# Routed units of 128 rows instead of 256, paired where they can be, with a new placing of the passes

## The edit

A unit is 128 rows. In all but the last two blocks of a group an entry of the table is a pair of units (256 rows of one expert, as before); the last two blocks have four entries of 128 rows, which take the experts' odd units and, where there are fewer of these, pairs cut in two. A group of 2,048 tokens then has 10 blocks instead of 12, one of 4,096 has 18 instead of 20; there are 76 routed blocks instead of 88, and 108 in all instead of 120. The table takes more steps on VectorE. `START`, `STORE_AT` and `SENDS` are placed anew.

```diff
-UT = 2
-UNIT = UT * P
-UNITS = BT // UT
+UNIT = P
+PAIR = 2 * UNIT
+PAIRS = BLOCK // PAIR
+UNITS = BLOCK // UNIT
...
-START = ((-12, -8, -4, 0), (10, 18, 26, 34), (49, 63, 75, 87), (112, 124, 136, 148), (186, 193, 201, 209), (217, 224, 231, 238))
+START = ((-12, -8, -4, 0), (8, 15, 22, 29), (50, 62, 74, 86), (98, 110, 122, 134), (163, 168, 176, 184), (191, 196, 201, 208))
...
-STORE_AT = ((196, 203, 222, 226), (230, 234, 240, 246))
-SENDS = (... ("f", 1, 0), ("f", 1, 1), ("f", 1, 2), ("g", 2, 0), ("f", 1, 3), ("g", 2, 1), ("g", 2, 2), ...
+STORE_AT = ((178, 186, 202, 204), (206, 210, 214, 220))
+SENDS = (... ("f", 1, 0), ("f", 1, 1), ("f", 1, 2), ("f", 1, 3), ("g", 2, 0), ("g", 2, 1), ("g", 2, 2), ...
                                    # from here on as before:
         ("f", 2, 0), ("g", 2, 3), ("f", 2, 1), ("f", 2, 2), ("g", 3, 0), ("f", 2, 3), ("g", 3, 1), ("g", 3, 2), ("f", 3, 0),
         ("g", 3, 3), ("f", 3, 1), ("f", 3, 2), ("f", 3, 3), ("g", 4, 0), ... ("g", 4, 3), ("g", 5, 0), ... ("g", 5, 3))
...
+    ODD_BLOCKS = experts // UNITS
+    NP = [b * PAIRS for b in NB]
+    LONE = ODD_BLOCKS * UNITS
+    ALONE = [(b - ODD_BLOCKS) * PAIRS for b in NB]
...
-        def unit_of(n, h):
-            return first_unit[BLOCKS[n][1]] + BLOCKS[n][2] * UNITS + h
+        def entries(n):
+            _, j, i = BLOCKS[n]
+            pure = NB[j] - ODD_BLOCKS
+            if i < pure:
+                return [first_entry[j] + i * PAIRS + h for h in range(PAIRS)]
+            return [first_entry[j] + ALONE[j] + (i - pure) * UNITS + h for h in range(UNITS)]
...
-                    for h in range(UNITS):
-                        row = look_up(sp, rtab, unit_of(n, h), XROWS - UNIT)
-                        sp.dma_start_transpose(xT[:, slot, :, h * UNIT:(h + 1) * UNIT], xbuf[bass.ds(row, UNIT), :])\
+                    own = entries(n)
+                    span = BLOCK // len(own)
+                    for h, at in enumerate(own):
+                        row = look_up(sp, rtab, at, XROWS - PAIR)
+                        sp.dma_start_transpose(xT[:, slot, :, h * span:(h + 1) * span], xbuf[bass.ds(row, span), :])\
                             .then_inc(block_in[slot], 16)
...
-                es = [look_up(act, etab, unit_of(n, h), SH) for h in range(UNITS)] if routed(n) else [SH]
+                es = [look_up(act, etab, at, SH) for at in entries(n)] if routed(n) else [SH]
```

More of the change, by code:

```diff
@@ L61 @@
 BIAS_AT = -10
-STORE_AT = ((196, 203, 222, 226), (230, 234, 240, 246))
-SENDS = (("f", 0, 0), ("f", 0, 1), ("f", 0, 2), ("f", 0, 3), ("f", 1, 0), ("f", 1, 1), ("f", 1, 2), ("g", 2, 0), ("f", 1, 3),
[3 rows of a table removed]
+STORE_AT = ((178, 186, 202, 204), (206, 210, 214, 220))
+SENDS = (("f", 0, 0), ("f", 0, 1), ("f", 0, 2), ("f", 0, 3), ("f", 1, 0), ("f", 1, 1), ("f", 1, 2),
[4 rows of a table added]
 def macaron_block(nc, x, wq, wk, wv, wo, gate_w, gate_b, w1, b1, w2, b2, ws1, bs1, ws2, bs2, out):
@@ L89, in macaron_block @@
     NB = [-(-r // UNITS) for r in RT]
-    SPARE = [b * UNITS - r for b, r in zip(NB, RT)]
-    base, first_unit, rows = [], [], 0
+    ODD_BLOCKS = experts // UNITS
+    NP = [b * PAIRS for b in NB]
+    LONE = ODD_BLOCKS * UNITS
+    ALONE = [(b - ODD_BLOCKS) * PAIRS for b in NB]
+    base, first_entry, rows = [], [], 0
     for j in range(len(GROUPS)):
         base.append(rows)
-        first_unit.append(sum(NB[:j]) * UNITS)
-        rows += experts * CAP[j] + UNIT
+        first_entry.append(sum(ALONE[:j]) + j * LONE)
+        rows += experts * CAP[j] + PAIR
     SHARED_ROWS = rows
     XROWS = SHARED_ROWS + 4 * PER_GROUP * CHUNK
-    NU = sum(NB) * UNITS
-    RTM = max(RT)
+    NU = sum(ALONE) + len(GROUPS) * LONE
+    NPM = max(NP)
+    RTM = NPM + LONE
     BLOCKS = []
@@ L151, in macaron_block @@
         ecap = {cap: sb(f"ecap{cap}", [P, experts]) for cap in sorted(set(CAP))}
-        tri = sb("tri", [1, experts, experts])
-        nidx = sb("nidx", [1, RTM])
-        zero = sb("zero", [P, UT, 2 * P], BF16)
+        tri = sb("tri", [P, experts, experts])
+        nidx = sb("nidx", [1, NPM])
+        lidx = sb("lidx", [1, LONE])
+        second = sb("second", [1, LONE // 2, 2])
+        zero = sb("zero", [P, 2, 2 * P], BF16)
         xT = sb("xT", [P, RING, 2, BLOCK], BF16)
@@ L187, in macaron_block @@
         pos = sb("pos", [P, PER_GROUP, K2])
-        posge = sb("posge", [P, PER_GROUP * K2, experts])
+        posge = sb("posge", [P, PER_GROUP * K2, 2 * experts])
         shift = sb("shift", [P, PER_GROUP * K2])
-        hop = sb("hop", [P, experts])
+        hop = sb("hop", [P, experts, 2])
+        bounds = sb("bounds", [P, experts, 2])
         gix = sb("gix", [P, chunks, K2], I32)
@@ L214, in macaron_block @@
         cnt_i = sb("cnt_i", [P, experts], I32)
[L215 to L218, removed]
+        nb_i = sb("nb_i", [P, 2, experts], I32)
+        nb = sb("nb", [P, 2, experts])
+        cumm = sb("cumm", [P, 2, experts, experts])
+        more = sb("more", [1, experts])
+        odds = sb("odds", [P, experts])
+        span = sb("span", [P, experts])
+        rowe = sb("rowe", [1, RTM])
+        rowh = sb("rowh", [1, LONE // 2, 2])
+        cum = sb("cum", [P, 2, experts])
         le = sb("le", [1, RTM, experts])
@@ L309, in opens_group @@
             return n < TOTAL and routed(n) and BLOCKS[n][2] == 0
-        def unit_of(n, h):
-            return first_unit[BLOCKS[n][1]] + BLOCKS[n][2] * UNITS + h
+        def entries(n):
[4 more added lines that the diff above has]
+            return [first_entry[j] + ALONE[j] + (i - pure) * UNITS + h for h in range(UNITS)]
         def landed(n):
-            return sum(16 * (UNITS if routed(m) else 1) for m in range(n % RING, n + 1, RING))
+            return sum(16 * (len(entries(m)) if routed(m) else 1) for m in range(n % RING, n + 1, RING))
         def stores_until(r, slot):
@@ L406, in pad_slots @@
                 for e in range(experts):
-                    row = look_up(sp, padrow[:, j, :], e, XROWS - UNIT)
-                    sp.dma_start(xbuf[bass.ds(row, UNIT), :].rearrange("(p j) d -> p j d", j=UT), zero[:, :, :])\
+                    row = look_up(sp, padrow[:, j, :], e, XROWS - PAIR)
+                    sp.dma_start(xbuf[bass.ds(row, UNIT), :], zero[:, 0, :])\
                         .then_inc(padded, 16)
@@ L450, in parts @@
                                 row = base[j] + experts * CAP[j]
-                                sp.dma_start(xbuf[row:row + UNIT, :].rearrange("(p j) d -> p j d", j=UT), zero[:, :, :])\
+                                sp.dma_start(xbuf[row:row + PAIR, :].rearrange("(p j) d -> p j d", j=2), zero[:, :, :])\
                                     .then_inc(zero_ready, 16)
@@ L503, in _ @@
             pool.memset(zero[:, :, :], 0.0).then_inc(const_ready, 1)
-            put(pool.memset(etab[:, :], SH))
             put(pool.memset(mask[:, :], 1.0))
@@ L507, in _ @@
             put(pool.memset(sel[:, :, :], 0.0))
-            put(pool.iota(nidx[:, :], [[1, RTM]], base=0, channel_multiplier=0, allow_small_or_imprecise_dtypes=True))
-            for j in range(len(GROUPS)):
-                put(pool.memset(rtab[:, first_unit[j]:first_unit[j] + NB[j] * UNITS], base[j] + experts * CAP[j]))
+            put(pool.iota(nidx[:, :], [[1, NPM]], base=0, channel_multiplier=0, allow_small_or_imprecise_dtypes=True))
+            put(pool.iota(lidx[:, :], [[-1, LONE]], base=LONE - 1, channel_multiplier=0, allow_small_or_imprecise_dtypes=True))
+            put(pool.iota(second[:, :, :], [[0, LONE // 2], [UNIT, 2]], base=0, channel_multiplier=0,
+                          allow_small_or_imprecise_dtypes=True))
             settle()
@@ L642, in expert_of @@
                     return [SH]
-                return [look_up(pe, etab, unit_of(n, h), SH) for h in range(UNITS)]
+                return [look_up(pe, etab, at, SH) for at in entries(n)]
             def at_expert(weights, e, cols):
@@ L989, in table @@
                 L, s0, nch = GROUPS[j]
-                rt = RT[j]
+                np_, rt = NP[j], NP[j] + LONE
                 start = ecap[CAP[j]]
-                rows = slice(first_unit[j] + SPARE[j], first_unit[j] + SPARE[j] + rt)
                 if j == 0:
@@ L1002, in table @@
                 step(dve.tensor_scalar(padrow[:, j, :], padf[:, :], float(base[j]), None, ALU.add))
-                step(dve.tensor_scalar(nb_i[:, :], cnt_i[:, :], UNIT.bit_length() - 1, None, ALU.arith_shift_right))
+                step(dve.tensor_scalar(nb_i[:, 0, :], cnt_i[:, :], PAIR.bit_length() - 1, None, ALU.arith_shift_right))
+                step(dve.tensor_scalar(nb_i[:, 1, :], cnt_i[:, :], UNIT.bit_length() - 1, None, ALU.arith_shift_right))
                 settle()
-                step(dve.tensor_copy(nb[:, :], nb_i[:, :]))
+                step(dve.tensor_copy(nb[:, :, :], nb_i[:, :, :]))
@@ L1006, in table @@
                 settle()
```

(63 more changed lines are left out.)

## The program it belongs to

```python
def _L0_ffn_ref(x, ...):                    # E, K, HID = 8, 2, 512
    logits = xf @ gate_w + gate_b
    top_w, top_i = jax.lax.top_k(logits, K)
    gw = jax.nn.softmax(top_w, axis=-1)
    combine = (gw[:, :, None] * jax.nn.one_hot(top_i, E)).sum(axis=1)
    for e in range(E):
        h = gelu(xf @ w1[e] + b1[e])
        out = out + combine[:, e:e + 1] * (h @ w2[e] + b2[e])
    shared = gelu(xf @ ws1 + bs1) @ ws2 + bs2
    return out + shared

x = x + 0.5 * _L0_ffn_ref(layernorm(x), ...)
x = x + _L0_attn_ref(layernorm(x), ...)     # 16 heads of width 8, softmax over a Gram of features
x = x + 0.5 * _L0_ffn_ref(layernorm(x), ...)
```

## The kernel as it stood

| | |
|---|---|
| time, median of 3 runs | 896.84 us (894.21 to 900.23) |
| profiled execution: time, span | 896.83 us, 895.1 us |
| TensorE busy | 810.6 us, 91% |
| VectorE busy | 686.2 us, 77% |
| ScalarE busy | 546.6 us, 61% |
| GpSimd busy | 540.4 us, 60% |
| scatters, GpSimd L530 | x256, 1,039 ns each |
| gathers, GpSimd L544 | x256, 1,038 ns each |
| gelus, ScalarE L800 | x832, 520 ns each |
| mean granted TensorE clock | 0.969 |

### Profiler output for the unedited kernel

The page is one execution under the profiler, slowest core; times in us unless marked ns, Lnnn a source line. Parts: engine busy times, 40 slices in busy tenths (PEclk is TensorE's granted clock), DMA queues, the critical chain, the costliest instruction groups (busy, mean ns, idle before and its releaser), DMA issues.

```text
span 895.1 us, 29025 instructions
## 1 busy us (share of the span) xinstructions
PE 810.6 (91%) x9547; PEld 716.5 (80%) x9578; DVE 686.2 (77%) x2142; ACT 546.6 (61%) x1256; POOL 540.4 (60%) x543
## 2 busy tenths in 40 slices
PE   2558899999999899999998999988999999999995
PEld 2346589999999898989766789888898898998774
DVE  6875987877876978788689799887876656666885
ACT  3545568668665867666644577755767665666441
POOL 3577715557774767342677753763070777777775
PEclk9968999999999999999999999999999999999998
DMA  7945425567756644535353435553445667895542
GB/s 222 287 125 133 127 59 131 134 159 172 160 132 149 137 116 93 142 79 119 101 123 110 115 77 125 117 125 92 91 129 134 139 154 153 182 180 145 139 121 86
DMA packets 232793, 118.89 MB, mean 133 GB/s; under 512 B 141583, under 2 KB 223310, under 8 KB 232654
## 3 DMA queue, kind: packets, MB, share of 16 engines
q1 hardware_dynamic: 216270, 83.44, 39.3%
q0 software_dynamic: 16384, 33.59, 15.7%
HBM read 25.99 MB, written 59.51 MB: 96 GB/s over the span
## 4 chain that ended last, share of the span: by engine, by line
PE 64%; DVE 14%; ACT 8%; issue 6%; POOL 5%; DMA 2%; SPq 1%; ACTq 0%; POOLq 0%; DVEq 0%
PE yps L682 9%; PE yps L683 8%; PE yps L684 8%; PE hps L660 8%; PE hps L661 8%; PE hps L659 8%; ACT xn L764 3%; PE c L627 3%; PE c L594 3%; POOL yg L544 3%; DVE gl L1113 3%; ACT g L800 3%; PE yps L674 2%; POOL slots_in L530 2%; PE c L621 2%
## 5 line engine op out<-in xcount | busy, mean ns | idle before, releaser
L800 ACT ACTIVATE g<-hps,b1t 128x256 f32<-128x256 f32 (+1 forms) x832 | 350.3, 520 | 118.6 <-PE hps L661 116.5
L530 POOL DMA_INDIRECT slots_in<-xhl,idx x256 | 265.9, 1039 | 255.0 <-DVE idx L974 144.0
L1113 DVE TENSOR_TENSOR gl<-g 128x512 bf16<-128x512 f32 x480 | 315.5, 692 | 110.4 <-ACT g L800 98.0
L682 PE MATMUL yps<-w2h,g 128*128 (+1 forms) x1920 | 333.1, 221 | 2.4 <-DVE gl L1113 2.3
L684 PE MATMUL yps<-w2h,gl 128*128 (+1 forms) x1920 | 332.6, 221 | 0.0
L683 PE MATMUL yps<-w2l,g 128*128 (+1 forms) x1920 | 332.6, 221 | 0.0
L544 POOL DMA_INDIRECT yg<-slots_out,gix x256 | 265.7, 1038 | 90.6 <-issue 77.4
L660 PE MATMUL hps<-xT,w1h 128*128 128x256 bf16 (+1 forms) x832 | 245.3, 295 | 2.2 <-issue 0.5
L661 PE MATMUL hps<-xT,w1l 128*128 128x256 bf16 (+1 forms) x832 | 245.3, 295 | 0.0
L659 PE MATMUL hps<-xT,w1h 128*128 128x256 bf16 (+1 forms) x801 | 233.0, 291 | 3.8 <-issue 1.9
L682 PEld LDWEIGHTS yps<-w2h,g 128*128 128x128 bf16 x1920 | 189.6, 99 | 8.2 <-DVE gl L1113 3.8
(11 more groups left out here) (140 smaller groups left out, 679.3 us busy)
## 6 DMA issues: line engine op xcount, KB each, us to landing
slots_out<-yout SPq DMA_DIRECT2D x88, 256.0 KB
slots_in<-xhl SPq DMA_DIRECT2D x16, 512.0 KB
slots_in<-zero SPq DMA_DIRECT2D x54, 128.0 KB
X<-in_L_attn_x_dram SPq DMA_DIRECT2D x8, 512.0 KB, 4.9
wst<-in_L_ffn_w_dram SPq DMA_DIRECT2D x16, 256.0 KB, 4.6
slots_in<-xhl,idx POOLq DMA_INDIRECT x256
yg<-slots_out,gix POOLq DMA_INDIRECT x256
out_dram<-X SPq DMA_DIRECT2D x32, 128.0 KB
```

Source lines behind the costliest of these rows:

```text
L530: pool.indirect_dma_start(xbuf[:, :], bass.IndirectOffsetOnAxis(idx[:, f % 2, a:a + 1], 0), xhl[:, f % 2, a % TILES, :], None).then_inc(sc ...
L682: pe.matmul(bank[:, t, :], gh, at_expert(w2h, e, cols), start=False, stop=False)
L800: last = act.activation(g32[:, n % 2, j, own], hps[j][:, own], ACT.Gelu, bias=b1t[:, bass.ds(e * HC + j, 1)])
L1113: dve.tensor_tensor(gl[:, g, j, :], g32[:, g, j, :], top_half(g32[:, g, j, :]), ALU.subtract).then_inc(lo_done, 1)
```

## Expected

TensorE, 91% busy, was taken to bound most of the kernel, GpSimd's scatters and gathers the end. Chunk 7's second scatter near 682 us, or 10 less, plus about 203 gave 885 or 875; predicted 882, range 858 to 904.

## Measured

The edit cost 4.6% of the run time.

The changed kernel takes 937.03 us (median of 4 runs, 934.79 to 939.47), against 895.92 us for the kernel before: ratio 1.0458, 95% interval 1.0428 to 1.0488. It is 41 us slower, though it runs 12 fewer blocks.

What follows compares the result with a forecast made beforehand.

Steps and rivals of the forecast that it cites:

- seven blocks fewer ahead of GpSimd's last scatter: Half block 168 becomes 154 for chunk 7's second scatter: 38 us earlier, which alone would give an end at 857 us.
- VectorE's waits for gathers, 28 us: VectorE, then TensorE, wait 15 to 20 us at chunk 4's combine and 10 to 15 at chunk 5's; scatter near 682.
- 12 blocks fewer at 5.49 us are 66 us: TensorE streaming saved by cutting blocks from 120 to 108, at the price of a routed block without attention; not all returned.
- The mixed blocks stream the same columns, perhaps 1 us a block on ScalarE: Blocks with four entries: same columns in more instructions, 16 gelus instead of 8 on ScalarE, perhaps 1 us a block.
- Chunk 4's gather stands behind a scatter: On GpSimd, behind chunk 2's second scatter; gather ends some 42 us after half block 94, VectorE there after about 14.
- at worst 45: VectorE regains nothing between its two waits, so the ends of all passes slip by 45 us or more.
- The slower way that the forecast named, 910 us: Passes slip 45 us or more, last combine adds 5: 910 us; slower by over 1% had chance 0.17.
- From chunk 7's second scatter to the end it is 203 us: End of kernel: no gather is removed, so GpSimd alone needs about 203 us from that scatter's start.
- the 20.3 of the forecast: GpSimd's time for a scatter or gather of one chunk, about 20.3 us.

## Afterwards

### Why the prediction was wrong

The forecast was 882 us (858 to 904), faster; the measured time is 937.03 us, 4.6% slower than 895.92.

**The main cause.** The new places bring the last group's blocks forward but leave two gathers behind scatters in GpSimd's order. The scatter of chunk 2's second pass starts at 436.0 us and takes about 22 us, chunk 4's gather follows at 457.7, and VectorE, due for chunk 4 since 447.6, stands 21.4 us; for chunk 5 it stands again, 8.7 us. Behind it TensorE runs out of work: it is busy for 37 us less than before between 450 and 560 us, and has a mean granted clock of 0.81 there instead of 1.00. With nothing changed but the places of these two gathers in GpSimd's order the kernel took 903.06 us: 34 of the 41 us.

**The second cause.** A mixed block, with four experts, costs 3.0 us more than one with two, of the same columns. Put into the kernel before, in 12 blocks, that alone took it from 896.14 to 931.89 us. In the changed kernel with two experts of 256 rows in each mixed block, which sends half of their rows through the wrong expert, the time was 923.22 us, 14 us less; with the two gathers moved as well it was 894.28 us, 43 us less.

**The step that failed.** The forecast took it that seven blocks fewer ahead of GpSimd's last scatter, that of chunk 7's second pass, bring it 38 us earlier, less only VectorE's waits for gathers, 28 us: 692.2 - 38 + 28 = 682 us. It started at 727.5. Of the 45 us in between, 28 were the gain that did not come: with both causes taken away the scatter started at 682.4 us, not at 654, so the shorter plan was worth 10 us there and not 38. The mixed blocks, left out of that sum, were 11 us (693.2 with the gathers moved, 682.4 with both), and VectorE's waits 6 us more than forecast (727.5 to 693.2 is 34).

Step by step:

- *12 blocks fewer at 5.49 us are 66 us, and 38 of them count ahead of the scatter.* The count and the price of a block of pairs are right (5.5 us between starts in the changed kernel). The gain was not: the sum took the places of the work as if only blocks stood between them.
- *The mixed blocks stream the same columns, perhaps 1 us a block on ScalarE.* On ScalarE it was 1.3 us a block, and TensorE did not wait for it. The price lies on TensorE, where the forecast had nothing: 3.0 us a block. In the trace the mixed block has 16 address operations instead of 8 for the 16 matmuls of one line of `down`, and matmuls 0.10 to 0.12 us apart where they were 0.055; with such blocks put into the kernel before TensorE stood 9.6 us more for its own instructions over the 12. Eight such blocks lie ahead of the scatter, 24 us at that price, of which 11 to 12 showed there in the changed kernel.
- *Chunk 4's gather stands behind a scatter, VectorE waits for it and again for chunk 5's; 28 us, at worst 45.* The mechanism was right, and its size nearly: 32.4 us of VectorE's waiting, 34 us of the kernel's time. The slower way that the forecast named, 910 us, rested on these waits alone and fell short too.
- *From chunk 7's second scatter to the end it is 203 us.* Right for the changed kernel: 206 us. It is not fixed, though: the run with both causes gone had 210 us, and the kernel before with four experts in 12 blocks 214, though neither has another gather. A chunk's scatter takes 21.0 to 21.3 us by the rows of before, not the 20.3 of the forecast.
- *The table* was told as more steps and left out of the sum. It takes VectorE 11.0 instead of 7.0 us for a group of four chunks, and 8.5 to 8.9 instead of 5.3 to 5.4 us for one of two. Most of the new steps work on a few numbers (1 x 8 or 128 x 8 values) and take 0.15 to 0.25 us each in the trace. The Trainium skill (VectorE: DVE Perf Modes, section "The TRN2 errata — SBUF-src ops pay a fixed extra latency per instruction") says that operations that read SBUF pay a fixed extra latency per instruction and not a constant factor; these rows agree with it, with 0.15 us for 8 values and 0.69 us for 512. One table now shares its half block with the start of chunk 4's softmax, and TensorE stood 11.0 us for that; for the softmax (`prob`) it had stood 5.5 us in all before, and 20.0 us after.

Where the 28 us went is read from the trace and not shown by a run. In the run with both causes gone 24 of them were lost by chunk 4's second scatter, at 534.0 us. Ahead of it TensorE stood 14.1 us for split activations up to 430 us (2.3 us in the whole kernel before), where VectorE had stood 10.2 us for gathers of the first second passes, and 11.2 us for `prob` behind the longer table. No run took these waits away alone, so this part stays open.

The removed blocks also had a use as cover. With the new units nearly at the old places the kernel took 969.57 us: TensorE stood 36.4 us for the rows of three groups that had not been loaded yet, where it had stood 1.2 us for such rows. So the blocks that the change removes had covered the time in which GpSimd scattered the next group's last chunk. The changed kernel, with its new places, shows none of those waits and has the ones for gathers instead.

### What to carry to other kernels

Before counting removed work of the busiest engine as gain, look at what it covers: for each thing that the engine picks up later (a group's rows, a chunk's gather), set the time from request to readiness against the distance that is left, in the new schedule. A queue that works in a fixed order is part of that distance; two entries changed in order were worth 34 us here. And smaller pieces can cost more than their columns: here blocks of four looked-up experts cost TensorE 3.0 us more than blocks of two, so price it by one experiment that cuts a kernel's blocks up without changing anything else.

### What the runs showed of the hardware

A block of 512 rows with four looked-up experts took 3.0 us more than one with two (35.8 us for 12 blocks), at the same number of streamed columns and, where looked at, at a granted clock of 1.00.

TensorE stood from about 458 to 471.9 us in the changed kernel. The granted clock was 1.00 until 463 us and 0.50 (1.2 GHz) from 465 to 475 us, and the 128-column matmuls that followed the wait started 0.107 us apart:

```profile
473.18 0.31 PE L706 MATMUL yps<-w2h,g 128*128 128x128 bf16 x1
473.28 0.31 PE L707 MATMUL yps<-w2l,g 128*128 128x128 bf16 x1
473.39 0.31 PE L708 MATMUL yps<-w2h,gl 128*128 128x128 bf16 x1
```

The 48 matmuls of that `down` took 4.9 us from the first start to the last, against 2.6 us in the block of pairs at 2.4 GHz, so the wait cost TensorE 2.3 us beyond its own length. It then stood another 6.2 us for `xn`, and no run shows what the lower clock alone cost the kernel. The clock rose for a moment at 477 us, fell again when TensorE stood from 477 to 483, and was 1.00 from 487 us on, with TensorE busy throughout.
